# Attention and feed-forward kernel: the first four pipeline steps written engine by engine, raw output weights moved to input slots, and the order of the last feed-forwards

### Which function is being tuned?

```python
def attention(x, context):            # x: (4, 2048, 512), context: (4, 128, 384), 16 heads of 32
    q, k, v = x @ w_q + b_q, context @ w_k + b_k, context @ w_v + b_v
    weights = softmax(einsum('bqhd,bkhd->bhqk', heads(q), heads(k)) / sqrt(32))
    return merge(einsum('bhqk,bkhd->bqhd', weights, heads(v))) @ w_o + b_o

def ffn(x):
    real = x @ cos(theta + theta_noise)   # 512 x 512
    imag = x @ sin(phi + phi_noise)       # 512 x 512
    return sqrt(real * real + imag * imag)

x = x + attention(layernorm(x), ctx_768)
x = x + ffn(layernorm(x))
```

### Which lines change?

Steps -2, -1, 0 and 1 get instruction orders of their own. VectorE's are four functions, `startup_a` to `startup_d` (steps -2 to 1); TensorE's step -1 is written out by itself; ScalarE and GpSimd get other places for the preparation of angles and weights. In steps 0 and 1 the first transposes of tile s+2 move from the end of the step to the next step, between its two output projections. The range reduction of angle block 1 goes from VectorE to GpSimd. The raw w_o is loaded into an input slot and a squares buffer rather than the buffer of the exponentials; blocks 1 and 2 of the angles are loaded there; the loads are reordered to suit. The four feed-forward products of a tile go cos, cos, sin, sin rather than cos, sin, cos, sin, in every step. In the last steps, which have no queries, the first two feed-forward products come ahead of the second transposes. The core of the diff:

```diff
-V_BANK = (2, 3, 2, 3)
+V_BANK = (2, 3, 2, 0)
...
-DVE_ANGLES, DVE_ANGLE_STEPS = (0, 1, 2, 3, 5, 6), 6
-POOL_ANGLES, POOL_ANGLE_STEPS = (4, 7), 10
-ANGLE_BUFFER = (0, 1, 2, 3, 4, 5, 6, 2)
+DVE_ANGLES, DVE_ANGLE_STEPS = (0, 2, 3, 5, 6), 6
+POOL_ANGLES, POOL_ANGLE_STEPS = (1, 4, 7), 10
...
-        w_in = (probs_flat[:, FT * D:2 * FT * D].rearrange("p (f d) -> p f d", f=FT),
-                probs_flat[:, 0:FT * D].rearrange("p (f d) -> p f d", f=FT))
+        w_in = (((probs_flat[:, FT * D:2 * FT * D].rearrange("p (f d) -> p f d", f=FT), slice(0, FT)),),
+                ((xres[:, 3], slice(0, FT // 2)), (sq_real[:, 0], slice(FT // 2, FT))))
         wk_in = v_sb[:].rearrange("p b d -> p (b d)")[:, 0:CT * D].rearrange("p (c d) -> p c d", c=CT)
         wv_in = (xres[:, 2, 0], xres[:, 2, 1], sq_imag[:])
         ctx_t = (xn[:, 1, 0], xn[:, 1, 1], rden[:].rearrange("p a t -> p (a t)"))
         bv_row = att[:].rearrange("p a t -> p (a t)")
 
-        angle_in = [(xres[:, 3], xres[:, 4], xres[:, 5], sq_real[:, 0], sq_real[:, 1], angles[:, 0:2], angles[:, 2:4])[i]
-                    for i in ANGLE_BUFFER]
+        angle_in = (xres[:, 5], probs_flat[:, 0:2 * D].rearrange("p (n d) -> p n d", n=2),
+                    probs_flat[:, 2 * D:4 * D].rearrange("p (n d) -> p n d", n=2),
+                    xres[:, 4], sq_real[:, 1], angles[:, 0:2], angles[:, 2:4], xres[:, 5])
...
                 if is_step(s, FIRST):
                     add_noise(0)
+                if is_step(s, FIRST + 1):
+                    reduce_angle(1, angle_part[:])
+                if is_step(s, 0):
+                    pool.wait_ge(dve_angle_step, DVE_ANGLE_STEPS * (DVE_ANGLES.index(3) + 1))
+                    reduce_angle(4, angle_part[:])
                 if t1.exists:
                     inverse_deviation(t1, 0, stats1_ready, vareps1_ready, rstd1_ready, xn1_ready)
                 if is_step(s, FIRST):
                     add_noise(1)
+                    add_noise(2)
                 elif is_step(s, FIRST + 1):
-                    for c in (2, 3, 4):
+                    for c in (3, 4, 5, 6):
                         add_noise(c)
-                    reduce_angle(4, angle_part[:])
                 elif is_step(s, 0):
                     pool.wait_ge(rows_loaded, 32)
-                    for c in range(SUB + 1):
-                        add_bias(Tile(c))
-                    add_noise(5)
-                    add_noise(6)
+                    add_bias(Tile(0))
+                    add_noise(7)
+                    add_bias(Tile(1))
+                elif is_step(s, 1):
+                    add_bias(Tile(2))
+                elif is_step(s, 2):
+                    add_bias(Tile(3))
+                    add_bias(Tile(4))
                 elif t1.exists:
                     add_bias(t1)
                 if done.exists and not is_step(done, NT - 1):
...
-                    if u % 2:
-                        wait(act, sum_ready, tile, SUB, u // 2)
-                    act.activation(sq_imag[:] if u % 2 else sq_real[:, tile.parity, u // 2], bank[:, FFN_BANK[u], :],
+                    if u >= SUB:
+                        wait(act, sum_ready, tile, SUB, u - SUB)
+                    act.activation(sq_real[:, tile.parity, u] if u < SUB else sq_imag[:], bank[:, FFN_BANK[u], :],
                                    ACT.Square).then_inc(sq_done, 1)
...
                 if is_step(s, 0):
-                    act.wait_ge(wlo_ready, 2)
+                    act.wait_ge(trig_lo, 3)
                 if s.exists:
                     for k in range(HG):
                         exps(k)
-                if is_step(s, 1):
-                    for c in (2, 3, 4):
-                        trig(c)
-                    act.preload_act_table_set(EXP_LN_SET)
+                if is_step(s, 0):
+                    weights_hi(wo, 1)
+                if is_step(s, 1) or is_step(s, 2):
+                    transposed_hi(q_tile, xt1, TR1_BANK, tr1_mm, xt1_hi)
                 if is_step(s, 2):
                     for c in (5, 6, 7):
                         trig(c)
...
                     query_hi(0)
                     query_hi(1)
                 if is_step(s, FIRST + 1):
-                    trig(1)
-                    weights_hi(wo, 1)
+                    for c in (0, 1, 2):
+                        trig(c)
                     act.preload_act_table_set(EXP_LN_SET)
+                if ffn.exists and not q_tile.exists:
+                    square(ffn, 0)
+                    square(ffn, 1)
                 if x2_tile.exists:
                     transposed_hi(x2_tile, xt2[:, x2_tile.parity], TR2_BANK, tr2_mm, xt2_hi)
                 if s.exists:
                     inverse_sums(1)
-                if ffn.exists:
+                if is_step(s, 0):
+                    for c in (3, 4):
+                        trig(c)
+                    act.preload_act_table_set(EXP_LN_SET)
+                if ffn.exists and q_tile.exists:
                     if is_step(ffn, 0):
-                        act.wait_ge(trig_lo, ANGLE_TILES)
+                        act.wait_ge(trig_lo, FT + 1)
                     square(ffn, 0)
                     square(ffn, 1)
-                    if is_step(ffn, NT - 1):
-                        last_roots(0)
+                if ffn.exists:
                     square(ffn, 2)
-                    if is_step(ffn, NT - 1):
-                        square(ffn, 3)
-                        last_roots(1)
+                if is_step(ffn, NT - 1):
+                    last_roots(0)
+                    square(ffn, 3)
+                    last_roots(1)
                 if q_tile.exists:
                     wait(act, maxt_mm, q_tile, 1, 1)
                     act.activation(negmax[:], bank[:, MAXT_BANK, 0:T], ACT.Copy, scale=-1.0).then_inc(negmax_ready, 1)
-                if t1.exists:
+                if t1.exists and not is_step(s, 0) and not is_step(s, 1):
                     transposed_hi(t1, xt1, TR1_BANK, tr1_mm, xt1_hi)
                 if is_step(s, FIRST):
                     k_hi(2)
                     k_hi(3)
...
-                    wait(dve, sq_done, tile, 2 * SUB, 2 * w + 2)
+                    wait(dve, sq_done, tile, 2 * SUB, SUB + w + 1)
...
+                def startup_b():
+                    x_stats()
+                    query_lo(0)
+                    query_lo(1)
+                    maxima(0)
+                    dve.wait_ge(rows_loaded, 16)
+                    values_in(0)
+                    maxima(1)
+                    values_in(1)
+                    wait(dve, rstd1_ready, t1, 1, 1)
+                    wait(dve, tr1_mm, t1, 2, 0)
+                    normalise(t1, 0, 0, xn1_ready)
+                    normalise(t1, 0, 1, xn1_ready)
+                    values_in(2)
+                    for c in (0, 1, 2):
+                        trig_rest(c)
+                    values_in(3)
+                    transposed_lo(t1, xt1, TR1_BANK, xt1_hi, xt1_ready)
+
+                def startup_c():
+                    reduce_angle(3)
+                    weights_lo(wo, 1)
+                    attended_a(0)
+                    attended_b(0)
+                    attended_c(0)
+                    attended_split(0)
+                    x_stats()
+                    query_lo(0)
+                    query_lo(1)
+                    maxima(0)
+                    wait(dve, rstd1_ready, t1, 1, 1)
+                    wait(dve, tr1_mm, t1, 2, 0)
+                    normalise(t1, 0, 0, xn1_ready)
+                    normalise(t1, 0, 1, xn1_ready)
+                    maxima(1)
+                    attended_a(1)
+                    attended_b(1)
+                    attended_c(1)
+                    attended_split(1)
+
+                def startup_d():
+                    reduce_angle(5)
+                    x_stats()
+                    transposed_lo(q_tile, xt1, TR1_BANK, xt1_hi, xt1_ready)
+                    residual_and_first_half()
+                    query_lo(0)
+                    query_lo(1)
+                    transposed_lo(x2_tile, xt2[:, x2_tile.parity], TR2_BANK, xt2_hi, xt2_ready, (0,))
+                    maxima(0)
+                    transposed_lo(x2_tile, xt2[:, x2_tile.parity], TR2_BANK, xt2_hi, xt2_ready, (1,))
+                    wait(dve, rstd1_ready, t1, 1, 1)
+                    wait(dve, tr1_mm, t1, 2, 0)
+                    normalise(t1, 0, 0, xn1_ready)
+                    normalise(t1, 0, 1, xn1_ready)
+                    maxima(1)
+                    attended_a(1)
+                    attended_b(1)
+                    attended_c(1)
+                    attended_split(1)
+
+                def residual_and_first_half():
+                    if x2_tile.exists:
+                        wait(dve, xb_ready, x2_tile, 1, 1)
+                        residual(0)
+                        residual(1)
+                        aggregate(x2_tile, 1, bn2_done, stats2_ready)
```

(174 more changed lines are left out.)

29 lines of the change are left out of this document (9 added, 20 removed).

### What did one profiled run look like?

One profiled execution on the slowest core, in us unless ns is written; L12 is line 12 of the kernel. 1 busy time (PEld: TensorE's weight loads), 2 busy tenths in 40 slices (PEclk: granted clock), 3 DMA queues, 4 the chain that ended last, 5 costly groups with the idle time before them and its releaser, 6 DMA issues.

```text
span 1144.2 us, 22754 instructions
## 1 busy us (share of the span) xinstructions
PE 1086.1 (95%) x9596; PEld 851.8 (74%) x9596; DVE 764.1 (67%) x1208; ACT 552.1 (48%) x928; POOL 257.5 (23%) x293
## 2 busy tenths in 40 slices
PE   7666799999999999999999999999999999999987
PEld 4354668778787787878787887787877877787666
DVE  5787867676677677666776776766766676666631
ACT  5333544455555454555555544555554445555422
POOL 1634211222222211222222112222222112221110
PEclk9878799999999999999999999999999999999989
DMA  9100000111110011111100011111100111100000
GB/s 340 56 1 19 1 20 38 38 38 38 38 38 25 15 39 38 38 38 38 38 38 19 20 38 38 39 38 38 38 20 20 38 38 38 38 20 20 19 19 37
DMA packets 15526, 44.20 MB, mean 39 GB/s; under 512 B 2496, under 2 KB 3008, under 8 KB 15424
## 3 DMA queue, kind: packets, MB, share of 16 engines
q1 hardware_dynamic: 15424, 42.74, 10.3%
HBM read 25.96 MB, written 16.78 MB: 37 GB/s over the span
## 4 chain that ended last, share of the span: by engine, by line
PE 90%; DVE 6%; issue 2%; ACT 1%; DMA 1%; POOL 0%; SPq 0%; POOLq 0%
PE bank L781 63%; PE bank L838 11%; PE bank L827 6%; PE bank L874 5%; PE bank L857 3%; DVE rowmax L632 1%; DVE xn L605 1%; PE bank L973 1%; DMA xres<-n_L_ffn_theta_noise_dram 1%; PE bank L803 1%; DVE xres L576 1%; PE bank L796 0%; DVE rden L669 0%; DVE sq_real L576 0%; DVE qt L657 0%
## 5 line engine op out<-in xcount | busy, mean ns | idle before, releaser
L781 PE MATMUL bank<-wcos,xt 128*128 128x512 f32 x768 | 198.0, 407 | 1.3 <-ACT sq_imag L483 0.7
L781 PE MATMUL bank<-wsin,xt 128*128 128x512 f32 x768 | 192.2, 399 | 0.0
L781 PE MATMUL bank<-xt,wq 128*128 128x256 f32 x1536 | 191.2, 283 | 0.0
L781 PE MATMUL bank<-wo,att_t 128*128 128x512 f32 x768 | 190.5, 404 | 0.0
L781 PEld LDWEIGHTS bank<-xt,wq 128*128 128x128 f32 x1536 | 184.4, 188 | 4.8 <-issue 0.5
L384 POOL TENSOR_TENSOR vareps<-meanvar,eps 128x2 f32<-128x2 f32 x64 | 20.7, 324 | 715.8 <-DVE meanvar L613 715.8
L781 PEld LDWEIGHTS bank<-wo,att_t 128*128 128x128 f32 x768 | 143.9, 191 | 37.2 <-issue 0.4
L781 PEld LDWEIGHTS bank<-wcos,xt 128*128 128x128 f32 x768 | 141.3, 190 | 34.3 <-ACT sq_imag L483 1.1
L781 PEld LDWEIGHTS bank<-wsin,xt 128*128 128x128 f32 x768 | 142.5, 189 | 32.5
L649 DVE TENSOR_TENSOR xt<-bank,xt 128x512 fp32r<-128x512 f32 x128 | 85.2, 686 | 115.0 <-ACT xt L494 114.9
L632 DVE TENSOR_REDUCE rowmax<-bank 128x16 f32<-128x2048 f32 x64 | 146.1, 2282 | 0.2 <-PE bank L857 0.2
(11 more groups left out here) (111 smaller groups left out, 1323.6 us busy)
## 6 DMA issues: line engine op xcount, KB each, us to landing
xres<-in_x_dram SPq DMA_DIRECT2D x32, 512.0 KB, 3.5
out_dram<-xres SPq DMA_DIRECT2D x31, 512.0 KB, 2.6
probs<-in_L_xattn_w_q_dram SPq DMA_DIRECT2D x1, 1024.0 KB, 9.1
probs<-in_L_xattn_w_o_dram SPq DMA_DIRECT2D x1, 1024.0 KB, 10.7
probs<-in_ctx_dram SPq DMA_DIRECT2D x1, 768.0 KB, 4.5
v_sb<-in_L_xattn_w_k_dram SPq DMA_DIRECT2D x1, 768.0 KB, 6.3
xres<-in_L_ffn_theta_dram SPq DMA_DIRECT2D x3, 256.0 KB, 7.6
xres<-n_L_ffn_theta_noise_dram SPq DMA_DIRECT2D x3, 256.0 KB, 7.6
```

Source lines behind the costliest of these rows:

```text
L781: last = pe.matmul(out_, left(a, f), right(b, f), start=(f == 0 and n == 0), stop=(f == FT - 1 and n == 2))
```

### How fast was the old version?

| | before |
|---|---|
| profiled execution, us | 1146.05 |
| span of its trace, us | 1144.2 |
| TensorE busy, us (share) | 1086.1 (95%) |
| VectorE busy, us (share) | 764.1 (67%) |
| ScalarE busy, us (share) | 552.1 (48%) |
| GpSimd busy, us (share) | 257.5 (23%) |
| granted TensorE clock over the span | 0.972 |
| TensorE busy / VectorE busy / granted clock, 30 to 60 us | 20.75 / 21.64 / 0.89 |
| the same, 60 to 90 us | 21.12 / 26.57 / 0.77 |
| the same, 90 to 120 us | 15.94 / 22.05 / 0.75 |
| the same, 120 to 150 us | 23.94 / 21.71 / 0.80 |
| the same, 150 to 180 us | 30.00 / 20.83 / 1.00 |
| the same, 1110 to 1144 us | 27.64 / 5.57 / 0.85 |
| TensorE's two waits for the second normalisation after 1060 us | 6.4, the longer 4.0 |

### What happened to the run time?

Faster: a run takes 2.9% less time than it did.

The changed kernel takes 1110.85 us (median of 4 runs, 1110.38 to 1111.65) beside 1145.56 us before (1140.24 to 1148.48): a ratio of 0.9706, 95% interval 0.9679 to 0.9733, or about 35 us. The forecast was 1123 us, between 1113 and 1134 us: the right way, and too small a gain.

A forecast was written before the change was run, and what follows sets the result against it. VectorE paces the start and TensorE is busy at full clock in the middle, so the ends decide: 18 us less some 3, plus 1 to 2 for clock and 5 at the end, about 22; 1145 - 22 = 1123 us, 8 in 10 between 1113 and 1134.

The forecast's parts named there:

- The end: Last steps: wait for the second normalisation covered, leaving about 2 us; most of 2.7 us back behind it; together 5 us.
- VectorE sets the pace at the start, and TensorE's 9.43 us wait in step 1 comes from the reduction: Step 1: moving the range reduction to the step's start, under scores and projection, gives about 7 us back.
- The moved transposes: Steps 0 and 1: parting the transposes from the step's end gives about 1 us in each.
- Step 0: Moving the reduction ahead shortens the 6.02 us wait by about 3 us; parting the transposes gives about 1 us.
- Step -1: The 2.21 us split of w_o leaves the chain and maxima come ahead of normalisation: about 4 us gained.
- Step 2: Step 2 gains about 2 us.
- Less 3 us because VectorE stays nearly full: First steps: some 3 us off the 18 us, as VectorE remains nearly full in step 0, its work only moved.
- A clock gain of 1 to 2 us: Start: with fewer holes the granted clock should rise earlier, for 1 to 2 us.
- The middle stays as it is: From 180 us to the last steps: TensorE busy throughout at full clock, no work added there, so no change.
- The strongest way to the other side: Steps -1 to 1: GpSimd's reductions and ScalarE's Sin blocks hold them about 25 us, ending near 1148 us; slower: 0.03.

### Why was the prediction right in direction and too small in size?

The main cause of the measured outcome, 1145.56 to 1110.85 us, is the new order of the first steps, VectorE's above all: 21.3 of the 34.3 us between the two traces lie ahead of step 3, and 11.7 of them in step 1, where VectorE no longer does a whole range reduction of an angle block directly ahead of the queries' low parts. With that reduction alone put back, step 1 grows from 31.7 to 39.2 us and the kernel takes 1118.55 us. The order of the last steps comes next: alone on the kernel before, it gives 1133.82 us against 1144.22 us.

The prediction counted 22 us, and the traces differ by 34.3 us. The end was priced about 5 us too small, the first steps about 5 us, of which 3 us are a cut that failed, and the steady steps, put at nothing, came out 2.8 us shorter.

- **VectorE sets the pace at the start, and TensorE's 9.43 us wait in step 1 comes from the reduction.** Right, and shown by putting it back: the wait goes from 1.42 to 7.43 us. It was priced at about 7 us, and moving it back cost 7.5 us, though in that run the reduction took 6.0 us beside a reduction of GpSimd's, and 4.7 us before the change. The whole of step 1 was priced at 8 us and gave 11.7. The moved transposes, priced at 1 us a step, cost 1.6 us in step 1 when put back. About 2.6 us of the step have no experiment of their own; the traces place 1.8 us of them in TensorE's wait for the first maxima, which fell from 3.61 to 1.81 us as VectorE now takes these maxima between the two low parts of the second transposes. The prediction had no term for that. Another reduction, of block 3, also left the step: it ran from 85.05 to 90.44 us before the change and lies in step 0 since. What that gave is open.
- **Step 0: 3 us by its reduction's place and 1 us by the transposes.** It gave 6.2 us. Put back alone, the reduction costs 2.4 us, the transposes 3.4 us and the split of w_o 3.0 us of the step; the three don't add up, as they come to 8.8 us. The split had been priced in step -1, but its cost stood in step 0: before the change the exponentials of step 0 waited for it, and TensorE for them, 4.8 us. The transposes were priced at 1 us, while before the change they took 1.94 us at low clock behind a wait of 1.02 us for the attention output.
- **Step -1: about 4 us.** All that lies ahead of step 0 fell by 3.3 us, where traces of the same programs differ by 2 us. The split of w_o isn't the reason: with it put back in step -1, step 0 started at 43.40 us, against 45.13 us. As the traces have it, the maxima lie ahead of the normalisation and of an angle block's split, and TensorE's wait of 3.66 us between them is gone; the wait for the first normalisation in step -2, grown from 0.9 to 4.2 us, took part of that back. No run tried either alone.
- **Step 2: 2 us.** It was 0.2 us. The wait in it fell from 4.23 to 3.25 us, but the transposes that left step 1's end are now done in step 2, for 0.87 us.
- **Less 3 us because VectorE stays nearly full.** This step failed. VectorE is as full as was said (busy 23.7 of the 25.2 us of step 0), yet nothing had to be taken off: the sum of the parts, at 18 us, was below the 21.3 us that came. Nor was its work only moved: ahead of step 3 VectorE was busy for 120.5 us before and 113.4 us after, and 3.4 us of that are the reduction of angle block 1, which is GpSimd's now. A clock gain of 1 to 2 us was added apart, where the long wait carries its own: from the second transposes to the maxima of step 1, TensorE took 4.65 us for the same work behind the wait of 9.43 us, and 2.49 us behind the wait of 1.42 us, 2.2 us less.
- **The end: 5 us.** The term that missed by most; it was 10.2 us. Step 31 gave 4.0 us where a part of its wait of 2.4 us had been counted, by the sum of the other terms about half a microsecond: the wait, 2.47 us, went whole, and with it 1.6 us of low clock in the transposes and values behind it. Steps 32 and 33 gave 6.1 us: the waits for banks and normalisation fell from 5.3 to 2.5 us (the remaining 2 us had been foreseen), the 48 products of the feed-forward about the second transposes from 14.2 to 11.7 us, and the transposes, left out of the sum, by about 1 us.
- **The middle stays as it is.** It fell by 2.8 us, 0.10 us a step, 0.07 of it in the 48 products of the queries. The new product order isn't what does it: two kernels with the changed kernel's TensorE program have steps of 32.46 us, and the product order alone moved no time (ratio 1.0001). Whether the value belongs to a kernel or to a single execution is open, as each kernel has one trace, and so it isn't shown that these 2.8 us are the change's at all.
- **The strongest way to the other side,** GpSimd's reductions and ScalarE's Sin blocks holding steps -1 to 1 for 25 us: it isn't there. ScalarE is done with its three Sin blocks at 38.3 us, ahead of the maxima's transposes at 41.4 us. GpSimd's reduction of block 4 does delay the inverse deviation of step 0 to 63.95 us, but VectorE is at a maximum from 61.76 us for 2.29 us, so hardly anything waits for it. It costs something in another way: GpSimd's additions of the output bias come so late that they fall on the normalisation, which takes 2.90 us and not 0.98 us.

So the mechanisms were mostly right and the terms were too small at both ends: waits were priced without the low clock behind them, one wait of step 1 was overlooked, and a cut was made that no row bore out.

### What carries over to other kernels?

In a start-up where one in-order engine is full, look at what stands directly ahead of the result that TensorE waits for, and move work that nobody needs yet to a place where that engine's consumers are busy; here putting one block of six operations back cost 7.5 us. See what GpSimd does at the old and the new place, since the same block took 3.4, 4.7 or 6.0 us. Price a long wait of TensorE as the wait plus the slow stretch behind it, read from the same products at either clock. In the last steps of a pipeline, put products whose operands are long ready between a product and the elementwise chain that follows from it.

### What did the runs show of the hardware?

VectorE and GpSimd can hold each other up, and the trace shows it as a longer instruction and not as idle time. The last of the six operations of a reduction usually takes 0.43 us. At 14.92 us of the changed kernel it takes

```profile
14.92 1.50 DVE L594 TENSOR_SCALAR xres<-xres 128x512 f32<-128x512 f32 x1
```

while GpSimd's addition of noise, begun at 14.87 us, runs; and GpSimd's operation of 0.62 us takes

```profile
19.83 2.74 POOL L370 TENSOR_SCALAR angle_part<-probs 128x512 f32<-128x512 f32 x1
```

while VectorE splits w_q from 19.81 to 22.0 us. The normalisation of 2.90 us in step 0 lies beside GpSimd's additions of the output bias from 63.91 us on. The Trainium skill says in "SBUF — State Buffer", section "Who interferes with whom", that the two share one pair of ports, and that of two instructions which both need it the one issued first holds it for its whole length while the other is blocked. These three cases agree.

The start is also less steady than the rest. Four traces have the changed kernel's programs unaltered as far as step 0, and step 0 starts in them at 43.1, 43.1, 44.7 and 45.1 us, so a difference of up to 2 us in the first 45 us says nothing.

TensorE's 32.46 and 32.36 us for the same steady step, at a granted clock of 1.00, were not expected; the changed kernel and the one with the reduction of block 5 put back have them with the same TensorE program. Four traces have each value, and within a trace steps 3 to 29 keep it to 0.01 us.
